# Local attention with part of its softmax moved to ScalarE, the token shift moved to DMA, and an earlier first tile

**Profiler page.** How to read it: one execution, slowest core, us unless ns; L and a number is a source line. 1 busy time by engine, 2 the same in 40 slices (tenths; PEclk the granted TensorE clock), 3 DMA queues, 4 the chain that set the end, 5 groups by cost and what they waited for, 6 DMA issues and landing times.

```text
span 1893.5 us, 48744 instructions
## 1 busy us (share of the span) xinstructions
PE 1743.9 (92%) x19866; PEld 1001.8 (53%) x19866; DVE 1704.5 (90%) x1743; ACT 1412.1 (75%) x2611; POOL 1249.4 (66%) x916
## 2 busy tenths in 40 slices
PE   7999996689999999999999999999999999999886
PEld 2233332455656565556565655565656555655553
DVE  6788964999999999999999999999999999999964
ACT  0565665688888788878887888788878887888753
POOL 3011014899787867887778877878786788777731
PEclk8699999899999999999999999999999999999999
DMA  5211200000100000110001000010000010000000
GB/s 161 60 53 56 62 26 25 4 8 6 34 12 31 6 17 9 35 32 6 6 17 37 9 31 5 19 34 12 31 6 17 9 36 7 6 6 16 8 6 23
DMA packets 42502, 46.53 MB, mean 25 GB/s; under 512 B 7553, under 2 KB 34433, under 8 KB 42289
## 3 DMA queue, kind: packets, MB, share of 16 engines
q1 hardware_dynamic: 42288, 43.50, 7.7%
HBM read 32.80 MB, written 4.39 MB: 20 GB/s over the span
## 4 chain that ended last, share of the span: by engine, by line
PE 41%; DVE 30%; POOL 12%; issue 7%; ACT 7%; DMA 1%; SPq 1%; DVEq 0%; POOLq 0%; ACTq 0%
PE ps_g L1060 5%; DVE ss L1422 5%; DVE rot L1444 5%; PE ps_o L1116 5%; PE ps_g L1104 5%; POOL rstd L973 4%; PE ps_g L1146 4%; PE ps_s L1091 3%; PE ps_s L357 3%; PE ps_f L1156 3%; PE ps_o L374 3%; DVE PT L1416 3%; PE ps_g L352 3%; DVE ss_max L1400 3%; DVE rcos L1430 3%
## 5 line engine op out<-in xcount | busy, mean ns | idle before, releaser
L1060 PE MATMUL ps_g<-wqk,xs 128*128 128x512 f32 x768 | 415.8, 626 | 42.0 <-ACT xs L1238 21.3
L944 POOL TENSOR_TENSOR rsin<-qk,scaled_tab 128x1024 f32<-128x1024 f32 x192 | 454.2, 2389 | 0.0
L1116 PE MATMUL ps_o<-zT,M 128*128 128x256 f32 x1536 | 348.4, 380 | 0.0
L1116 PEld LDWEIGHTS ps_o<-zT,M 128*128 128x128 f32 x1536 | 289.7, 190 | 70.6 <-issue 29.2
L1298 ACT COPY zT<-ps_g 128x512 f32<-128x512 f32 x384 | 197.2, 599 | 166.4 <-PE ps_g L1104 165.7
L1069 PEld LDWEIGHTS ps_g<-ident,rot 128*128 128x128 f32 x1536 | 195.4, 144 | 211.3 <-issue 158.2
L1255 ACT COPY qk<-ps_g 128x512 f32<-128x512 f32 x384 | 228.5, 596 | 48.2 <-PE ps_g L1060 41.0
L968 POOL TENSOR_TENSOR Pl<-Pl,rden_l 128x1024 f32<-128x1024 f32 x96 | 184.6, 1923 | 114.7 <-DVE rcos L1437 102.0
L1069 PE MATMUL ps_g<-ident,rot 128*128 128x128 f32 x1536 | 236.0, 278 | 2.5 <-ACT xnT L1311 2.1
L1444 DVE TENSOR_TENSOR rot<-rcos,rn 128x2048 f32<-128x2048 f32 x96 | 234.2, 2440 | 0.0
L1437 DVE TENSOR_TENSOR rcos<-rcos,rsin 128x2048 f32<-128x2048 f32 x96 | 221.4, 2306 | 12.5 <-POOL rsin L944 2.2
(11 more groups left out here) (141 smaller groups left out, 2855.1 us busy)
## 6 DMA issues: line engine op xcount, KB each, us to landing
wqk<-in_wqk SPq DMA_DIRECT2D x24, 256.0 KB, 3.0
Q<-q_parts SPq DMA_DIRECT2D x48, 96.0 KB
K<-k_parts SPq DMA_DIRECT2D x48, 96.0 KB
xw<-xw SPq DMA_DIRECT2D x96, 48.0 KB, 1.8
wvT<-in_wvT SPq DMA_DIRECT2D x6, 512.0 KB, 4.1
wo<-in_wo SPq DMA_DIRECT2D x6, 512.0 KB, 4.7
scaled_tab<-in_tab SPq DMA_DIRECT2D x24, 128.0 KB, 2.1
w<-in_w SPq DMA_DIRECT2D x6, 341.0 KB, 3.1
```

Of the source, the lines that this page charges most:

```text
L944: nc.gpsimd.tensor_tensor(r4[:, :, :, e, :], n4[:, :, :, 1 - e, :], sin[:, :, :, e, :].broadcast_to([128, 2, H, DH // 2]), ALU.mult).then_ ...
L1060: nc.tensor.matmul(bank_g("qk", T, j)[:], xs[:, it % 2, W + 128 * t:W + 128 * t + 128], wqk[:, S * j:S * j + S], start=True, stop=True).th ...
L1116: last = nc.tensor.matmul(ps_o[:, 0:256], M[(it // B) % 2][:, h, :], zT[:, h, 256 * half:256 * half + 256], start=h == 0, stop=h == H - 1)
```

**Timings so far.**

| | value |
|---|---|
| median of 3 runs | 1898.88 us |
| profiled execution, its time | 1895.4 us |
| its span | 1893.5 us |
| PE busy | 1743.9 us (92%) |
| DVE busy | 1704.5 us (90%) |
| ACT busy | 1412.1 us (75%) |
| POOL busy | 1249.4 us (66%) |
| chain that ended last | PE 41%, DVE 30%, POOL 12%, issue 7%, ACT 7% |

**Task.**

```
x = layernorm(x + dense_attention(x))              # 16 heads, softmax over 512 keys
y = x
for i in range(6):
    t = shift_tokens(y)                            # upper 64 features come from the token before
    q, k, v = split(t @ Wqkv[i])                   # 16 heads of 64
    q, k = l2norm(q) * q_scale[i], l2norm(k) * k_scale[i]
    q, k = rotate(q, cos, sin) * scale, rotate(k, cos, sin) / scale
    sim = 8.0 * q @ k.T                            # windows of 32 queries, own and earlier window: 64 keys
    sim = where(mask, -max_float, sim)
    y = softmax(sim) @ v @ Wo[i] + y
    a, gate = split(layernorm(shift_tokens(y)) * g + b @ W1[i] + b1)
    y = (a * gelu(gate)) @ W2[i] + b2 + y
out = layernorm(x + y)
```

**Patch.** Heads 0 to 7 of a tile keep their way: subtract in VectorE, one exponential in ScalarE, sum in VectorE. For heads 8 to 15 ScalarE reads the scores in PSUM, one head at a time, with the negated maximum as bias, and writes the exponentials and their sum. The factor 8 moves into the table of cosines and sines. Both token shifts, copies of ScalarE before, become two transfers each. The values of the first layer's weights are computed at the start of the program; q and k of tiles 0 and 1 are projected inside the last dense batch, copied out of PSUM by VectorE, and slots -3 to -1 run between the last steps of the dense layer. The buffers of the local layers are laid out anew, so that those needed early do not overlap the dense layer's live ones.

```diff
@@ dense layer, last batch: TensorE, VectorE, ScalarE, GpSimd
-                        if isinstance(b, int) and b == B and g == 0 and j in (3, 5, 6, 7):
-                            local.first_values((3, 5, 6, 7).index(j))
+                        if isinstance(b, int) and b == B and g in (1, 2) and j % 2:
+                            dense.d_total = ud.now() + DB
+                            local.project_qk(g - 1, j // 2)
...
                 if isinstance(b, int) and b == B:
-                    dense.d_total = ud.now() + DB
-                    local.begin()
+                    output_copied = transpose_output()
+                    local.slot(-2)
+                    project_output(output_copied, bank_m(), m_full)
+                    local.slot(-1)
                 if old:
                     transpose_y(b - 1)
...
+                        if isinstance(b, int) and b == B:
+                            if (g, j) == (0, 3):
+                                local.constants()
+                            if g in (1, 2) and j % 2:
+                                local.take_qk(g - 1, j // 2)
+                            if (g, j) == (2, 0):
+                                dve.wait_ge(a_full, A_SCORED)
+                                local.times_cos(0)
+                            if (g, j) == (2, 6):
+                                local.norms(0)
...
                 if isinstance(b, int) and b == B:
                     local.first_tables()
+                    pool.wait_ge(a_full, A_SCORED)
+                    local.slot(-3)
+                    local.clear_rest()
+                    local.slot(-2)
@@ local layers: the token shift, by ScalarE before, by transfers after
-                nc.scalar.copy(xs[0:64, it % 2, c0:c0 + 128], x[0:64, base:base + 128]).then_inc(xs_done, 1)
-                nc.scalar.copy(xs[64:128, it % 2, c0 + skip:c0 + 128], x[64:128, base - 1 + skip:base + 127]).then_inc(xs_done, 1)
...
-                nc.scalar.copy(xs2[0:64, :], x[0:64, base:base + S]).then_inc(xs2_done, 1)
-                nc.scalar.copy(xs2[64:128, 1:S], x[64:128, base:base + S - 1]).then_inc(xs2_done, 1)
...
+                sp.dma_start(xs[0:64, it % 2, c0:c0 + 128], x[0:64, base:base + 128]).then_inc(xs_moved[T % NT], 16)
+                sp.dma_start(xs[64:128, it % 2, c0 + skip:c0 + 128], x[64:128, base - 1 + skip:base + 127]).then_inc(xs_moved[T % NT], 16)
...
+                sp.dma_start(xs2[0:64, :], x[0:64, base:base + S]).then_inc(xs2_moved, 16)
+                sp.dma_start(xs2[64:128, 1:S], x[64:128, base:base + S - 1]).then_inc(xs2_moved, 16)
@@ local layers, ScalarE: the exponentials, at j = 1 and j = 2 of a slot
-            def exps(T):
-                act.wait_ge(sub_done, T + 1)
-                nc.scalar.activation(P[:, T % 2], P[:, T % 2], ACT.Exp, scale=QK_SCALE).then_inc(exp_done, 1)
+            def exps(T, part):
+                if part == 0:
+                    act.wait_ge(sub_done, T + 1)
+                    nc.scalar.activation(P[:, T % 2, 0:8, :], P[:, T % 2, 0:8, :], ACT.Exp).then_inc(exp_done, 1)
+                    if T >= 2:
+                        act.wait_ge(rden_done, T - 1)
+                for h in range(8 + 4 * part, 12 + 4 * part):
+                    nc.scalar.activation(P[:, T % 2, h, :], ps_s[:, 1, h - 8, :], ACT.Exp, bias=neg_max[:, T % 2, h:h + 1],
+                                         accum_out=den[:, T % 2, h:h + 1]).then_inc(exp_done, 1)
@@ local layers, VectorE
-                nc.vector.tensor_reduce(ss_max[:], s, AX.X, ALU.max).then_inc(max_done, 1)
+                if T >= 2:
+                    dve.wait_ge(exp_done, 9 * (T - 1))
+                nc.vector.tensor_reduce(neg_max[:, T % 2], s, AX.X, ALU.max, negate=True).then_inc(max_done, 1)
...
-                nc.vector.tensor_tensor(P[:, T % 2], s, each(ss_max[:]).broadcast_to([128, H, 2 * W]), ALU.subtract).then_inc(sub_done, 1)
+                nc.vector.tensor_tensor(P[:, T % 2, 0:8], ps_s[:, 0], each(neg_max[:, T % 2, 0:8]).broadcast_to([128, 8, 2 * W]), ALU.add).then_inc(sub_done, 1)
...
-                nc.vector.tensor_reduce(den[:], P[:, T % 2], AX.X, ALU.add).then_inc(den_done, 1)
+                nc.vector.tensor_reduce(den[:, T % 2, 0:8], P[:, T % 2, 0:8], AX.X, ALU.add).then_inc(den_done, 1)
...
+            def invert_sums(T):
                 dve.wait_ge(den_done, T + 1)
-                nc.vector.reciprocal(rden[:, T % 2], den[:]).then_inc(rden_done, 1)
+                dve.wait_ge(exp_done, 9 * (T + 1))
+                if T >= 2:
+                    dve.wait_ge(norm_done, T - 1)
+                nc.vector.reciprocal(rden[:, T % 2], den[:, T % 2]).then_inc(rden_done, 1)
```

More of the change, by code:

```diff
@@ L157, in dense_attention @@
         CH = 2 + 2 * G + G + 1
+        A_SCORED = B * (2 + 4 * H) + 2 * (B - 1)
         dense = Kept()
         dense.pv_full, dense.pv_total = pv_full, G * B
-        dense.d_free = d_free
+        dense.d_free, dense.s_xF = d_free, s_xF
         def turns(engine, body, counters):
@@ L269, in body @@
                         stack(b + 1, 0)
+                    if isinstance(b, int) and b == B and g < 3:
+                        local.shift(g)
             turns(sp, body, [])
@@ L296, in body @@
                     nc.gpsimd.tensor_tensor(rstd[:], mv[:, :, 1], keep.half[:, 0:NT], ALU.pow).then_inc(s_rstd, 1)
+                    if not cur:
+                        local.slot(-1)
                     pool.wait_ge(s_y, NT * b)
@@ L392, in transpose_output, with project_output @@
                 return ua.now() + 2
-            def project_output(copied):
+            def project_output(copied, ps, full):
                 pe.wait_ge(a_free, copied)
-                ps = bank_d()
                 for t in range(NT):
                     last = nc.tensor.matmul(ps[:, 128 * t:128 * t + 128], oT[:, 128 * t:128 * t + 128], wO[:], start=True, stop=True)
-                last.then_inc(d_full, 1)
+                last.then_inc(full, 1)
             def transpose_y(b):
@@ L420, in tensor @@
                     project_q_or_k(k, n, copied)
+            for chunk in range(4):
+                local.first_values(chunk, bank_d()).then_inc(d_full, 1)
             pe.wait_ge(s_const, 4)
@@ L456, in body @@
                                 project_v()
-                        if old:
+                        if old and cur:
                             if (g, j) == (3, 1):
@@ L460, in body @@
                             if (g, j) == (3, 3):
-                                if isinstance(b, int) and b == B:
-                                    local.first_values_taken()
-                                project_output(output_copied)
+                                project_output(output_copied, bank_d(), d_full)
                     if values:
@@ L466, in body @@
                 if isinstance(b, int) and b == B:
-                    dense.d_total = ud.now() + DB
-                    local.begin()
+                    output_copied = transpose_output()
+                    local.slot(-2)
+                    project_output(output_copied, bank_m(), m_full)
+                    local.slot(-1)
                 if old:
                     transpose_y(b - 1)
+                if isinstance(b, int) and b == B:
+                    pe.wait_ge(a_free, ua.now() + 2)
             turns(pe, body, [ud, ua, um])
@@ L505, in body @@
                                 nc.scalar.activation(P[:, ge % 2, i, t, :], full()[:], ACT.Exp, scale=SCORE_SCALE).then_inc(a_free, 1)
-                        if isinstance(b, int) and (b, g, j) == (B, 2, 0):
-                            local.first_shift()
+                        if isinstance(b, int) and b == B and (g, j) == (2, 0):
+                            local.squares(0)
                         if j == values_at[-1] and values:
@@ L516, in body @@
                         if old and (g, j) == (3, 1):
+                            if not cur:
+                                local.first_guess(0)
+                                local.squares(1)
                             nc.scalar.copy(oT[:], full()[:]).then_inc(a_free, 1)
                 if isinstance(b, int) and b == B:
-                    local.begin()
+                    local.slot(-2)
+                    local.slot(-1)
                 if old:
                     nc.scalar.copy(keep.xF[:, bass.ds((b - 1) * S, S)], full()[:]).then_inc(a_free, 1)
+                    act.wait_ge(a_free, ua.now() + 2)
+                    act.sem_inc(s_xF, 1)
             turns(act, body, [ua])
@@ L627, in vector @@
                     rotate(1, k, n)
+            for chunk in range(4):
+                local.first_values(chunk, full()).then_inc(d_free, 1)
+            dve.wait_ge(d_free, ud.now() + DB)
+            local.first_values_taken()
             def body(b, old, cur, new):
@@ L649, in body @@
                             if (g, j) == (3, 3):
-                                residual(b - 1)
```

(108 more changed lines are left out.)

103 lines of the change are left out of this document (43 added, 60 removed).

**Estimate beforehand.** The prediction took VectorE to set the pace before the change and TensorE to bind after it. From 1899 us it took 48 for the tiles and 20 for the entry, giving 1831; it predicted 1832 us, range 1795 to 1872.

**Effect.** Run time went up by 1.2%.

The kernel with the change took 1922.01 us (median of 4 runs, 1918.13 to 1927.28) against 1899.08 us (1893.81 to 1901.20) for the kernel before: ratio 1.012, interval 1.0092 to 1.0148. It is 1.2% slower, and the interval lies clear of 1.

What follows compares the result with a forecast made beforehand.

Steps and rivals of the forecast that it cites:

- VectorE sets the pace, and about 1.2 us a tile come off it: Local layers: VectorE, busy 383 of 400 us, sheds half its subtraction and row sum, about 1.2 us, falling to about 14.2.
- I had taken 48 for it and for the shifts taken off ScalarE: Local layers: a gain of 0.4 to 0.7 us a tile, taken as 0.5 over 96 tiles, 48 us.
- The eight exponentials cost 0.25 us each: ScalarE, each tile: eight exponentials of 64 elements, estimated from a 0.32 us PSUM copy at 0.25 us each, 2.0 in all.
- ScalarE, near 13.4 us a tile, is the emptiest of the three and so does not bind: Local layers: ScalarE nets about 0.8 us less, near 13.4 us a tile, still emptiest; TensorE then binds.
- A tile takes about 15.4 us: Local layers before the change: each VectorE group runs 12 or 13 times in 200 us, so about 15.4 us a tile.
- The floor that I drew for TensorE: Local layers: TensorE binds once VectorE is relieved, at 95% of 15.4, which is 14.7 us a tile.
- The entry into the local layers gives back 20 us: Dense end: projecting tiles 0 and 1 and running first slots there gives back about 20 us, limited by nearly full VectorE.
- The transfers of the token shift are hidden: Local layers: shifts made as transfers lie a slot or more ahead of their use, so their latency should be hidden.
- The strongest way to a slower kernel: Exponentials of 0.4 us or more between bank-freeing copies lengthen each tile by 0.3 us, about 1915 us; slower 0.08.

**Why the prediction was wrong.**

I forecast 1832 us and a kernel 3.5% faster; it took 1922.01 us, 1.2% slower.

**The main cause of the slowdown is the eight one-head exponentials on ScalarE, in two ways: where they stand and how long they take.** With one exponential of the same 512 elements in their place, which leaves out the bias and the sums, and VectorE's lighter load kept, the kernel took 1860.12 us. The 62 us between that and 1922.01 us divide so:

| step | us | difference |
|---|---|---|
| changed kernel | 1922.01 | |
| the eight moved behind the last copy of q and k | 1888.99 | 33 |
| and without their sums | 1874.31 | 15 |
| one exponential for eight | 1860.12 | 14 |

The third time is from another chip than the second and the fourth. By the ratios to the kernel before on the same chip the steps are 32, 19 and 16 us, and from their intervals I estimate that each may be off by 7 to 9 us. The last step also puts an exponential, of 0.60 us, back between the copies and drops the bias. The waits that the change added between VectorE and ScalarE are not behind the loss: in the changed kernel ScalarE is idle 0.0 us before these exponentials, and VectorE 1.0 us in 74 tiles before the inversion that needs their sums.

*Place, 33 us.* TensorE projects and transposes q and k through four PSUM banks, and each bank comes free by a ScalarE copy. The chain of the changed kernel goes copy, copy, exponential of 512 (0.53 us), four one-head exponentials (1.18 us), copy, copy, four more (1.14 us), copy. TensorE's phase of projections took 5.67, 5.77 and 5.78 us for it in three tiles of four, and 5.19, 5.29 and 5.29 us with the eight behind the copies. That is 1.45 us in four tiles, 35 us in all, so the phases account for the loss by place. One exponential of 0.60 us between the copies left the phases at 5.19 to 5.29 us: the length of the block decides.

*Time, 29 us.* Eight exponentials start 0.29 us apart, 2.3 us a tile. They weigh most in every fourth tile, where ScalarE also normalises, loads two function tables and computes the gates: in the changed kernel it is busy 20.65 of the 20.75 us from 978.31 to 999.06 us, and that tile's period went from 16.04 to 17.83 us (median). Without place as a cost it was 17.10 us, without sums 16.38 us, with one exponential 16.10 us.

Point by point:

- *VectorE sets the pace, and about 1.2 us a tile come off it.* Right in kind. 1.07 us a tile came off the subtraction and the sum, 0.24 us came back on a product of the rotation, and VectorE fell from 383 to 352 us busy in 400: 14.2 us a tile, as forecast, though from a tile time and a relief that were each somewhat off, so by luck. With the whole softmax put back the kernel took 1892.49 us, with one exponential in place of eight 1860.12 us, so the relief as such is worth 32 us. I had taken 48 for it and for the shifts taken off ScalarE.
- *The eight exponentials cost 0.25 us each.* The size was too small: 0.29 us from start to start, of which 0.09 us is the read of the sum, a separate instruction that I had not counted. This error is only 0.3 us a tile.
- *ScalarE, near 13.4 us a tile, is the emptiest of the three and so does not bind.* This is the step that failed. By its mean it was still the emptiest afterwards (347 us of 400, which is 14.0 us of a tile of 16.18), but a mean does not say which of its instructions another engine waits for. ScalarE works in order, and the copies that TensorE waits for stand in the same order as the exponentials; in one tile of four it had nothing to spare. What the runs showed in place of a free ScalarE is 33 us for the place of the eight exponentials and 29 us for their time. I had the time from 500 to 900 us as one number, where the four tiles of a batch differ.
- *A tile takes about 15.4 us.* That came from counting 13 repetitions in 200 us. From the starts of tiles 16 and 88 it is 15.79 us. The floor that I drew for TensorE, 95% of 15.4, was too low for the same reason; TensorE was busy 15.06 us a tile (381.52 of 400), not 14.7, and the fastest variant took 15.42 us a tile where I had forecast 14.9.
- *The entry into the local layers gives back 20 us.* It gave nothing: tile 0 was scored at 348.4 us, before at 345.2 us. The first slots did run inside the dense end, but in VectorE's order 11 us of rotations came ahead of the last dense normalisation, and TensorE stood 12.0 us for that. With the normalisation put first, tile 0 was scored at 341.7 us in the trace; the timed median stayed at 1921.69 us, within the spread of the runs. So that swap gives an entry only some 4 us ahead of the kernel before. TensorE still stood 10.8 us in it, for a copy that waits in ScalarE's order behind work of GpSimd. The forecast put down nothing for the order in which VectorE and ScalarE do the last dense steps and the work on the first tiles.
- *The transfers of the token shift are hidden.* Right. With the shift given back to ScalarE the kernel took 1958.42 us, so here the transfers save 31 to 36 us. With the old softmax, where VectorE binds, transfers and entry together were worth about 7 us. What a move off an engine brings depends on which engine binds once the rest of the change is in.
- *The strongest way to a slower kernel* named the mechanism, small exponentials between the copies that free the banks, and put the time at 1915 us. Its condition, 0.4 us or more each, was wrong: 0.29 us was enough, since four in a row already make a block of 1.2 us. I gave a slower kernel a chance of 0.08.

The Trainium skill, on the page ScalarE: Activation LUTs, in "What ACT_TABLE_LOAD costs", puts an ACTIVATE with a pointer as bias at about 280 ns plus 0.833 ns an element. By that I estimate 333 ns for 64 elements. The traces come near it: 310 ns at least and 372 ns in the median with sums, 316 and 353 ns without. The Trainium skill gives there 93 ns as the overlap of neighbours, by which I estimate 240 ns from start to start; here it was 0.20 us without sums and 0.29 us with them, and the measurement decides.

Open is how the 29 us of time divide between the sums and the number of instructions, to better than 7 to 9 us, and what the entry would be worth with the order of ScalarE and GpSimd mended too, in a kernel that ScalarE does not hold up.

**What to carry to other kernels.**

Before work is moved to an engine with a lower mean load, look at the timeline of that engine in its busiest stage and ask which of its instructions free a buffer for the pace-setter; new work that is long goes behind those, not between them. Moving the same eight instructions behind the last of the copies turned a loss of 1.2% into a gain of 0.5%, while one exponential of 0.60 us between them lengthened nothing. A sum written by ScalarE's activation is an instruction of its own, and eight exponentials of 64 elements with sums took about four times as long as one of 512 without.

**What the runs showed of the hardware.**

- The sum of an activation is read by a second instruction, 260 ns long in the trace and 0.09 us in the start-to-start time of its neighbours. Eight exponentials of 64 elements took 2.3 us with sums and 1.76 us without; one of 512 elements took 0.60 us.
- VectorE's products of two SBUF tensors lengthened beside GpSimd's: at 331.37 us a product of the rotation took 4.40 us while two of GpSimd's took 6.65 us together, where the medians of the steady part are 2.29 us and 4.67 us. In the steady part it happens in 15 tiles of 74: at 985.53 us the same product took 3.53 us, and GpSimd's pair of products, begun at 982.24 us, ended at 986.91 us, so that a full wait for it and then 2.29 us would make 3.67 us. The Trainium skill, on the page SBUF — State Buffer, in "SBUF: two separate sides", says that the two engines share a pair of ports as an exclusive lock for a whole instruction, also when VectorE's has two SBUF inputs and GpSimd's reads SBUF. These rows agree; no run here took the one away to time the other. In the dense end the products at 331.37 and 335.90 us took 8.6 us, 4.0 us more than two at the steady median.
